# Four orders changed in a two-layer attention and expert kernel: operand rows, event order of a step, placement of the causal mask, tile count and scatter order of the second expert layer

## What was changed

1. Tiles of layer 1's experts: 63 instead of 64 in each of "d" and "f". Unused slots of the index table point to one of four spare blocks of 128 rows (by slot) instead of one. GpSimd no longer waits for the scatter before.
2. The operands' contraction rows are laid out by dimension, then level, where they were by level, then dimension. The transfers carry the same bytes.
3. The order of a step is read from tables (maxima per slot, slots of "V"), and is not computed from weights any more. The transposes of the maxima follow 7 slots later, not 6; the inverse sums are started at unit 5, not 10; keys are loaded at unit 3, scaling at 12, not 14.
4. On SyncE's queue the inverse sums go out ahead of the next step's loads.
5. In "ba" GpSimd zeroes the exponentials on the diagonal as in "ea"; only the head with the steepest slope (1 of 16) keeps the mask matmul as well.
6. "C" works on two pairs of blocks in 2 x 64 output rows, with one VectorE copy for each pair, instead of four single blocks.

```diff
 E1, F1 = 32, 512
-NS1 = T // P + E1
+NS1 = (T - E1) // P + E1
+SPARE1 = 4
...
-    g0, o0 = run * 16 * (NS1 // RING), run * 16 * (NS1 // NY1)
+    uses = lambda ring, u: (NS1 - u + ring - 1) // ring
+    g0, o0 = ([run * 16 * uses(ring, u) for u in range(ring)] for ring in (RING, NY1))
     FC = F1 // P
...
                 for u in range(NY1):
-                    sp.wait_ge(s_o[u], o0 + 16 * (NS1 // NY1))
+                    sp.wait_ge(s_o[u], o0[u] + 16 * uses(NY1, u))
                 for q in range(NQ1):
...
                     pool.wait_ge(s_yc, n + 1)
-                    if n or run:
...
-                        pool.wait_ge(s_o[(n - 1) % NY1], o0 + 16 * ((n - 1) // NY1 + 1))
                     nc.gpsimd.indirect_dma_start(
...
 CUT = next(i for i in range(NA) if sum(COST[:i]) >= (1 - _OWN) * sum(COST))
-M_LATER, K_AT, C_AT = 6, 10, 23
+K_AT = 5
 RING_KINDS, NRING = ("A", "M", "C"), 3
 NEXP = 4
-LOAD_AT, SCALE_AT = (1, 3), 14
+LOAD_AT, SCALE_AT = 3, 12
...
+MAXIMA_AFTER = (
+          ("21110101201001002210020011212013001302100000300200130110111121111100210301100021"
+          "21110211020200102020211111301120022101020010031111111111201211012210110003200100"),
+          ("21110100012010021110022001232011101201210010100111120110111211003021110030101112"
+          "02011103021001030010211102202112002121001020321021021020111031100210020101130000"))
+VALUES_AFTER = ((2, 6, 9, 12, 17, 21, 27, 31, 35, 36, 40, 45, 51, 52, 59, 61, 65, 70, 72, 77,
+                81, 87, 90, 95, 99, 102, 106, 110, 114, 117, 120, 126, 131, 135, 139, 141, 145, 149, 154, 158),
+                (2, 6, 11, 12, 16, 22, 27, 28, 32, 38, 41, 45, 51, 53, 59, 61, 66, 68, 74, 78,
+                80, 86, 89, 94, 98, 102, 106, 111, 115, 119, 123, 125, 130, 133, 139, 141, 146, 150, 155, 156))
+M_LATER = (7, 7)
+MERGE_AFTER = (90, 117)
...
-    at = {}
-    put = lambda slot, *e: at.setdefault(slot, []).append(e)
...
-    def spread(d, items, slots):
-        total, weights = sum(COST[i] for i in items), sum(_WEIGHT[s] for s in slots)
-        where, done, passed = 0, 0, _WEIGHT[slots[0]]
-        for i in items:
-            while done * weights > passed * total and where < len(slots) - 1:
-                where += 1
-                passed += _WEIGHT[slots[where]]
-            put(slots[where], "A", (d, i))
-            done += COST[i]
-            if i in KIND_LAST:
-                k = KIND_LAST.index(i)
-                put(slots[where], "L", (d, k))
-                put(slots[where] + M_LATER, "M", (d, k))
...
-    spread(0, range(CUT, NA), range(NEXT_AT))
-    if with_next:
-        spread(1, range(CUT), range(NEXT_AT, NSLOT))
-    if with_prev:
-        put(HV * K_AT, "K", 0)
-        if two_maps:
-            for Q in range(QB):
-                put(HV * (C_AT + 2 * Q), "C", Q)
-    order = []
...
+    counts, where, later = MAXIMA_AFTER[two_maps], VALUES_AFTER[two_maps], M_LATER[two_maps]
+    items = [(0, i) for i in range(CUT, NA)] + [(1, i) for i in range(CUT)]
+    at, order = {}, []
     for n in range(NSLOT):
...
         order.append(("B", (j, hh)))
-        if hh == 2 and (j >= 2 or with_prev):
-            order.append(("V", j - 2))
-        order += at.get(n, [])
+        if n in where and (where.index(n) >= 2 or with_prev):
+            order.append(("V", where.index(n) - 2))
+        order += at.pop(n, [])
+        for _ in range(int(counts[n])):
+            d, i = items.pop(0)
+            if d and not with_next:
+                continue
+            order.append(("A", (d, i)))
+            if i in KIND_LAST:
+                k = KIND_LAST.index(i)
+                order.append(("L", (d, k)))
+                at.setdefault(min(n + later, NSLOT - 1), []).append(("M", (d, k)))
+        if with_prev and n == HV * K_AT:
+            order.append(("K", 0))
+        if with_prev and two_maps and n in MERGE_AFTER:
+            order.append(("C", MERGE_AFTER.index(n)))
     return order
...
                 signal(eng.dma_start(op.qx[at:at + n * DH, s, hh, :],
-                                     lq[3 - n, ds(r0 + h * DH, DH), :].unsqueeze(0).broadcast_to((n, DH, S))))
+                                     lq[3 - n, ds(r0 + h * DH, DH), :].unsqueeze(1).broadcast_to((DH, n, S))))
             at += n * DH
...
             for h, hh in enumerate(range(HV)[own]):
-                signal(pool.dma_start(op.kx[at[n]:at[n] + n * DH, s, hh, :], lk[0:n, r0 + h * DH:r0 + (h + 1) * DH, :]))
+                signal(pool.dma_start(op.kx[at[n]:at[n] + n * DH, s, hh, :], 
+                                      lk[0:n, r0 + h * DH:r0 + (h + 1) * DH, :].rearrange("l d s -> d l s")))
         signal(pool.dma_start(op.kx[0:op.F, s, own, :], op.constant(op.kc, st, g)))
...
         NK = len(KINDS)
+        NPAIR = QB // 2
...
                     else:
-                        last[bank] = (s_yn, (at - 1) * QB + a + 1)
+                        last[bank] = (s_yn, (at - 1) * NPAIR + a + 1)
             return out
...
+        def steep(st, hh):
...
+            return not two and SLOPES[(st * HV + hh) % NHEAD] * P > 80
...
                     if two:
-                        sp.wait_ge(s_yn, st * QB + Q + 1)
-                        sp.dma_start(yT[ds(st * YR, YR), Q * BLK:(Q + 1) * BLK], yo[0:YR, Q % 2, :]).then_inc(s_yo[Q % 2], 16)
+                        sp.wait_ge(s_yn, st * NPAIR + Q // 2 + 1)
+                        sp.dma_start(yT[ds(st * YR, YR), Q * BLK:(Q + 1) * BLK],
+                                     yo[(Q % 2) * YR:(Q % 2 + 1) * YR, Q // 2, :]).then_inc(s_yo[Q // 2], 16)
                     elif Q == 0:
...
                         sums_out(st - 1, 1 - s, use + s - 1)
+                        inverses_in(st - 1, 1 - s, use + s - 1)
                     if nxt:
...
                         load(st + 1, 1 - s)
-                    if prev:
-                        inverses_in(st - 1, 1 - s, use + s - 1)
                     if prev:
...
                         j = a[0]
-                        if two and j in DIAGONAL:
+                        if j in DIAGONAL:
                             masked(j, st)
-                        if j == LOAD_AT[two] and nxt:
+                        if j == LOAD_AT and nxt:
                             if prev:
...
                     slot = exp_slot(n)
+                    masking = r >= 0 and steep(st, hh)
                     last = nc.tensor.matmul(psB[:, slot, off:BLK], kx[0:KB, s, hh, kt * P:(kt + 1) * P],
-                                            qx[0:KB, s, hh, Q * BLK + off:(Q + 1) * BLK], start=True, stop=two or r < 0)
-                    if r >= 0 and not two:
+                                            qx[0:KB, s, hh, Q * BLK + off:(Q + 1) * BLK], start=True, stop=not masking)
+                    if masking:
                         last = nc.tensor.matmul(psB[:, slot, off:off + P], C["identb"], C["maskB"],
...
                     pe.wait_ge(s_exp, st * NSLOT + HV * (j + 1))
-                    if two and j in DIAGONAL:
+                    if j in DIAGONAL:
                         pe.wait_ge(s_pm, st * len(DIAGONAL) + DIAGONAL.index(j) + 1)
...
-                def difference(Q, st, s, slot):
+                def difference(pair, st, s, slot):
                     pe.wait_ge(s_z, st)
-                    nc.tensor.matmul(psA[0:YR, slot, 0:BLK], C["merge"], rec[:, 1 - s, Q * BLK:(Q + 1) * BLK],
-                                     start=True, stop=True).then_inc(s_af, 1)
+                    for r in range(2):
+                        Q = 2 * pair + r
+                        last = nc.tensor.matmul(psA[r * YR:(r + 1) * YR, slot, 0:BLK], C["merge"],
+                                                rec[:, 1 - s, Q * BLK:(Q + 1) * BLK], start=True, stop=True)
+                    last.then_inc(s_af, 1)
...
                 if two:
-                    for Q in range(QB):
+                    for pair in range(NPAIR):
                         pe.wait_ge(s_ar, steps * NA)
                         pe.wait_ge(s_mT, steps * NK)
-                        pe.wait_ge(s_yn, (steps - 1) * QB + max(Q - NRING + 1, 0))
-                        difference(Q, steps, steps % 2, (Q + NRL + NR) % NRING)
+                        pe.wait_ge(s_yn, (steps - 1) * NPAIR)
+                        difference(pair, steps, steps % 2, (pair + NRL + NR) % NRING)
...
-                def difference(Q, st, slot, count):
+                def difference(pair, st, slot, count):
                     dve.wait_ge(s_af, count)
-                    if not (isinstance(st, int) and (st - 1) * (QB // 2) + Q // 2 == 0):
-                        dve.wait_ge(s_yo[Q % 2], ((st - 1) * (QB // 2) + Q // 2) * 16)
-                    v.tensor_copy(yo[0:YR, Q % 2, :], psA[0:YR, slot, 0:BLK]).then_inc(s_yn, 1)
+                    if st > 1:
+                        dve.wait_ge(s_yo[pair], (st - 1) * 2 * 16)
+                    v.tensor_copy(yo[:, pair, :], psA[:, slot, 0:BLK]).then_inc(s_yn, 1)
...
```

(45 more changed lines are left out.)

## The computation

```python
# layer 0 attention: 16 heads of 16, linear bias, causal
scores = einsum('bhqd,bhkd->bhqk', q, k) / math.sqrt(Dh) + slopes * (pos_k - pos_q)
scores = where(causal, scores, -inf)
y = einsum('bhqk,bhkd->bhqd', softmax(scores), v)
...
# layer 1 attention: two maps for each of 16 heads, values of 32
a1, a2 = softmax(where(causal, att1, -inf)), softmax(where(causal, att2, -inf))
y = einsum('bhqk,bkhd->bqhd', a1 - lam * a2, v)
...
# layer 1 experts: one expert for each token
e = argmax(x @ gate_w); xs = x * sigmoid(max(x @ gate_w))
routed = silu(xs @ gate[e]) * (xs @ up[e]) @ down[e]
x = x + 0.5 * (shared(x) + routed)
```

## The kernel as it stood

| | before |
|---|---|
| device time, median of 3 (lowest to highest) | 5838.52 us (5822.99 to 5849.90) |
| the profiled execution's own time / its span | 5851.16 / 5849.4 us |
| TensorE, VectorE, ScalarE, GpSimd busy | 85%, 58%, 44%, 31% |
| mean granted TensorE clock | 0.916 of full speed |
| "ba", about 880 to 1740 us | 860 us |
| "d" expert loop, about 2660 to 3045 us | 385 us |
| "ea", about 3320 to 5090 us | 1770 us |
| "f" expert loop, about 5440 to 5818 us | 378 us |

### Its profile

How to read it: one execution, slowest core, us unless ns; L and a number is a source line. 1 busy time by engine, 2 the same in 40 slices (tenths; PEclk the granted TensorE clock), 3 DMA queues, 4 the chain that set the end, 5 groups by cost and what they waited for, 6 DMA issues and landing times. The chain is left out here.

```text
span 5849.4 us, 82564 instructions
## 1 busy us (share of the span) xinstructions
PE 4978.6 (85%) x28960; PEld 2669.0 (46%) x28960; DVE 3407.6 (58%) x6353; ACT 2566.4 (44%) x5102; POOL 1818.0 (31%) x1808
## 2 busy tenths in 40 slices
PE   6566489999997666499988999999999999879997
PEld 3455233333334455357973333333333333245896
DVE  7521478787756722241119788878888888453111
ACT  2311127666672311132215267766766766622221
POOL 2388411112101288533321122322222222104332
PEclk9787789999998688699998899999999999989998
DMA  3477571223313277606985411221221121130898
GB/s 106 113 154 151 119 195 34 55 45 66 66 21 101 77 159 155 152 22 214 332 284 191 109 36 42 57 54 43 48 63 43 45 66 42 24 103 1 274 319 270
DMA packets 501495, 650.54 MB, mean 111 GB/s; under 512 B 147710, under 2 KB 358846, under 8 KB 496478
## 3 DMA queue, kind: packets, MB, share of 16 engines
q1 hardware_dynamic: 368126, 492.26, 27.5%
q0 software_dynamic: 133056, 154.15, 13.5%
HBM read 484.79 MB, written 160.01 MB: 110 GB/s over the span
## 5 line engine op out<-in xcount | busy, mean ns | idle before, releaser
L1728 DVE TENSOR_REDUCE ea_mx<-ea_psA 128x1 f32<-128x512 f32 (+3 forms) x2304 | 1374.8, 654 | 254.5 <-PE ea_psA L1589 156.6
L1710 ACT ACTIVATE ea_pr<-ea_psB 128x512 f32<-128x512 f32 (+3 forms) x2560 | 1199.1, 536 | 582.1 <-PE ea_psB L1612 572.4
L1589 PE MATMUL ea_psA<-ex_kx,ex_qx 99*128 99x512 bf16 (+3 forms) x2560 | 869.4, 357 | 19.8 <-DVE ea_mx L1728 13.0
L1612 PE MATMUL ea_psB<-ex_qx,ex_kx 99*128 99x512 bf16 (+3 forms) x2560 | 847.1, 350 | 0.0
L1728 DVE TENSOR_REDUCE ba_mx<-ba_psA 128x1 f32<-128x512 f32 (+3 forms) x1152 | 687.0, 654 | 158.2 <-PE ba_psA L1589 109.2
L1710 ACT ACTIVATE ba_pr<-ba_psB 128x512 f32<-128x512 f32 (+3 forms) x1280 | 602.4, 536 | 303.4 <-PE ba_psB L1615 154.9
L1629 PE MATMUL ea_psO<-ea_pr,ea_vx 128*32 128x512 f32 (+3 forms) x5120 | 605.3, 545 | 31.4 <-POOL ea_pr L1558 24.4
L1589 PEld LDWEIGHTS ea_psA<-ex_kx,ex_qx 99*128 99x128 bf16 x2560 | 250.5, 98 | 552.0 <-DVE ea_mx L1728 427.5
L1589 PE MATMUL ba_psA<-bx_kx,bx_qx 108*128 108x512 bf16 (+3 forms) x1280 | 445.1, 365 | 8.2 <-DVE ba_mx L1728 4.4
L1612 PE MATMUL ba_psB<-bx_qx,bx_kx 108*128 108x512 bf16 (+3 forms) x1280 | 428.4, 352 | 22.6 <-DMA bx_qx<-ba_mT 22.4
L1612 PEld LDWEIGHTS ea_psB<-ex_qx,ex_kx 99*128 99x128 bf16 x2560 | 246.6, 98 | 313.1 <-ACT ea_pr L1710 137.4
(11 more groups left out here) (529 smaller groups left out, 8134.9 us busy)
## 6 DMA issues: line engine op xcount, KB each, us to landing
de_wg<-in_L_rg SPq DMA_DIRECT2D x64, 512.0 KB, 4.7
de_wu<-in_L_ru SPq DMA_DIRECT2D x64, 512.0 KB, 5.9
de_wd<-in_L_rd SPq DMA_DIRECT2D x64, 512.0 KB, 7.4
fe_wg<-in_L_rg SPq DMA_DIRECT2D x64, 512.0 KB, 4.7
fe_wu<-in_L_ru SPq DMA_DIRECT2D x64, 512.0 KB, 5.7
fe_wd<-in_L_rd SPq DMA_DIRECT2D x64, 512.0 KB, 7.3
ae_w<-in_L_w SPq DMA_DIRECT2D x64, 384.0 KB, 3.6
ce_w<-in_L_w SPq DMA_DIRECT2D x64, 384.0 KB, 3.8
```

Of the source, the lines that this page charges most:

```text
L1589: last = nc.tensor.matmul(psA[:, slot, at:at + n], qx[0:KB, s, hh, t * P:(t + 1) * P], kx[0:KB, s, hh, k:k + n], start=True, stop=not diag)
L1612: last = nc.tensor.matmul(psB[:, slot, off:BLK], kx[0:KB, s, hh, kt * P:(kt + 1) * P], qx[0:KB, s, hh, Q * BLK + off:(Q + 1) * BLK], start ...
L1710: nc.scalar.activation(pr[:, j % 4, hh, off:BLK], psB[:, exp_slot(n), off:BLK], ACT.Exp).then_inc(s_exp, 1)
L1728: v.tensor_reduce(out, src, AX.X, ALU.max).then_inc(s_ar, 1)
```

## Timing with the edit

New time over old: 0.9732, so faster.

| | before | after |
|---|---|---|
| device time, median of 4 runs each | 5837.49 us | 5679.93 us (5677.85 to 5684.22) |
| after / before, 95% interval | | 0.9732 (0.9718 to 0.9746) |
| profiled span | 5849.4 us | 5676.4 us |
| "ba", first to last value product | 866.9 us | 804.8 us |
| "ea", the same | 1753.6 us | 1674.0 us |

The kernel is 157.6 us faster by the medians; 98 us were forecast, and 5680 us lies in the range. Of the 173 us between the two profiled spans 142 lie in the attention stages and 24 in the expert loops.

The account below looks back on a forecast made before the run. The prediction took TensorE to bound both attention stages. Its terms, 28 - 10 + 30 + 25 + 12 + 13 = 98 us saved, gave 5740 us, with a range of 5655 to 5800 us.

Parts of the forecast that it names:

- TensorE bounds attention: Both attention stages: TensorE, busy 832.75 of 860 and 1713.78 of 1760 us, sets the time; only its stream or gaps count.
- The mask matmuls: First attention: 480 mask matmuls of 59 ns go, 28 us gained; 10 us lost again to waits for GpSimd's select.
- Merging: Attention: 68.6 us of merging matmuls; if the pairs overlap as the value products do, about 30 us go.
- Order tables, loads and inverses: Attention stages: these can only close TensorE's gaps of about 27 and 46 us; 25 of the 73 us gained.
- nothing but a part of those gaps: Attention operands: the new row layout changes transfers alone, at a DMA share of 0.21 to 0.23; no gain beyond gaps.
- the prediction's sum: Whole kernel: gains and losses of the parts simply add, to 98 us saved.
- Experts: Expert loops: two tiles fewer at about 5.8 us each save 12 us; gathers starting earlier save 13 us of idle time.
- The rival: Attention: TensorE waits for VectorE's maxima, 6 us more in each of 24 steps; ends near 5885 us; slower: chance 0.05.

## Looking back

### Why the prediction was right in direction and range, and too small by 60 us

The main cause of the gain is the row layout of the attention's operands. Laid out by dimension (16) before level (3 or 2), the loads of q and k keep all DMA engines busy, and what queues behind them waits less. Made alone on the kernel before it gave 66 us (5776.56 us against 5842.49 us; 48 to 78 us by the interval); taken out of the changed kernel alone it cost 205 us (5884.81 us). The Trainium skill, "DMA: Bandwidth & Descriptors", section "Why a DMA increments its semaphore by 16 and not by 1", says that a transfer is split over the largest number of engines up to 16 that divides the slowest dimension of more than one element on both its sides. By that, as an estimate, the old loads of three and two levels ran on 3 and 2 engines, and all new ones run on 16. The trace agrees: the DMA share stood at 0.1 to 0.2 through the tail of the old loads and near 0.9 through all of the new ones, and twelve query loads were issued in 10 us instead of 19.

**TensorE bounds attention.** Right: it was busy 97% of both stages, and every part acted by its stream or its gaps.

**The mask matmuls, 28 us, less 10 for waits on GpSimd's select.** 28 us was right: with the masks back on TensorE the kernel took 5708.19 us, 28 us more, and TensorE was busy for 27.5 us more in the first attention. Of the 10 us only about 4 were lost (that stage became 23.6 us shorter), because other parts made GpSimd ready in time: waits for the select were 1.7 us there in the changed kernel. With the order of events, the operand rows and the transfer timing of before they were 28.3 us, and the whole kernel took 5811.67 us.

**Merging, about 30 us.** Right by the trace, with no run that isolates it: a merging matmul went from 572 to 281 ns of busy time, and 8 x 0.291 us x 15 steps is 35 us. The nearest pair of runs agrees: with the rows changed alone TensorE was busy for 1691.74 us of the second attention, and with everything but the order tables changed, which in that stage adds the merging and the transfer timing, for 1661.39 us, 30 us less for the same matmuls at a clock of 1.00.

**"Order tables, loads and inverses can only close gaps: I take 25 of the 73 us", with the row layout worth "nothing but a part of those gaps".** This is the step that failed. Three things were mis-sized. First, the new row layout alone, on the kernel before, closed 52 us of idle time (27.6 to 4.1 us, 46.7 to 18.3 us). The prediction dismissed the layout as a change of transfers at a DMA share of 0.21 to 0.23, but a mean share over a stage says nothing of a burst: in the first attention the stores of the maxima landed late while the loads ran (22.4 us of TensorE's waits, none with the new rows alone), and in the second GpSimd waited 333.6 us for the inverse sums behind the loads, so that TensorE waited 24.4 us for its select (142.4 and 0.5 us with the new rows alone). Second, a gap was priced at its length only. The granted clock fell after it, in one case to a mean of 0.67 over 5 us of full work, and stood at 0.98 and 0.99 over the stages, which is up to 17 and 18 us more; it is 1.00 in both with the rows changed alone. The Trainium skill, "TensorE: Matmul & The Clock Gate", section "Part 1: The HAM clock gate", says that the gate passes half or all of the pulses by how busy TensorE was; the stretch at 0.67 after a wait of 7.6 us agrees. Together the two stages became 80 us shorter by the rows alone in the traces, 52 of idle time and 28 of clock and the like. Third, the order tables do more than close gaps: with the computed order put back alone (5704.91 us, 25 us more) the same matmuls kept TensorE busy for 16.4 us longer at a clock of 1.00, beside 5.6 us of idle time. Why that order packs them worse stays open. In all, TensorE's idle time in the two stages fell by 44 us and its busy time by 96, where 28 + 30 us of matmuls and 25 - 10 us of gaps were forecast.

**The parts do not add up, which the prediction's sum assumed.** The rows alone (66 us), masks (28), merging (35) and experts (24) already make 153 of 158 us, and yet the computed order put back cost 25 us and the transfer timing put back 35. The timing is needed since the masks moved: with the timing of before put back, TensorE waits 29.9 us for the select in the first attention, and the stage takes 850.0 us, 19 us longer than with the rows changed alone, although moving the masks and the tables each shorten it where the timing is the new one (by 24 and 9 us). The tables' 25 us do not come from that: with the computed order put back the waits for the select are 0.5 us in each stage. The timing also has a price: the second attention takes 11 us less without it (1662.9 us against 1674.0).

**Experts, 12 us for two tiles and 13 us for earlier gathers.** About right: the two expert loops of layer 1 fell by 5.3 and 18.3 us, 24 in all, of which two tiles of 5.5 us are 11. The first figure is loose: with the old experts the first loop took 354.8 us in one trace and 362.8 us in another. In the second loop TensorE's waits for the gathered rows went from 20.4 to 1.2 us. That this comes from the wait between scatters was not tried by itself.

**The rival, up to three maxima behind one slot on three PSUM banks, with 6 us more of waiting in each of 24 steps.** It did not happen: TensorE waited 11.0 us for VectorE's maxima in the second attention, at most 0.6 us at a time, and 15.9 us with the computed order.

### What to carry to other kernels

Look at a transfer's slowest dimension before its bytes: with a leading dimension of 3 or 2 the tail of the loads left most of the DMA engines' time unused (a share of 0.1 to 0.2), and what it delayed stood behind the loads in the queue or ran beside them. Read the DMA share over the burst, in slices of a microsecond, and not over the stage; and price a gap on TensorE with the slow clock that can follow it. When a change has several parts, what a part is worth depends on the others: alone and left out were 66 and 205 us for the same two lines.

### What the runs showed of the hardware that had not been expected

- The issuing queue itself slows down: six loads of 3, 2 and 1 levels took 13.64 us to issue with the level in front, 3.99 us with the dimension in front.
- The software queue moved 133,056 packets before and 87,936 after, for the same data: packets of 4 bytes fell from 68,676 to 23,684, all larger ones stayed within 2%. The new rows alone make that difference (88,128 packets).
- Two fp32 matmuls of 64 output rows each, into the two halves of one bank's rows, overlap: 281 ns of busy time each at a duration of 646 ns, against 572 ns when they followed one another.
- With two orders of the same matmuls in the two attention stages TensorE was busy for 2465.4 and 2449.0 us, at a clock of 1.00 in both.
- After a wait of 7.6 us the clock's mean was 0.67 over the next 5 us of uninterrupted work; after that it was 1.00 again.
